# Narrow attentions of a four-layer decoder: outputs of both halves of the heads in one PSUM bank, and a third bank in the ring of the other products

## What was changed

The outputs of both halves of the heads take bank 4, one after the other. Bank 5 joins the ring of the other products in front of banks 6 and 7. In layer 0 banks 0 and 1 still join later, which makes five banks there. No instruction of an engine changes other than the bank it uses and the counts it waits for.

```diff
@@ -1520,7 +1520,7 @@
     def places():
         ring = [0]
 
-        banks = [6, 7]
+        banks = [5, 6, 7]
 
         def misc(key):
             u.add(key, banks[ring[0] % len(banks)])
@@ -1558,7 +1558,7 @@
                 misc(("Y", b))
             b, i = pair(s, V_AT)
             if b is not None and i % 4 == 0:
-                u.add(("O", b, i // 4), 4 + i // 4)
+                u.add(("O", b, i // 4), 4)
             b, i = pair(s, T_AT)
             if b is not None:
                 u.add(("ST", b, 2 * i), 2), u.add(("ST", b, 2 * i + 1), 3)
```

## The computation

```python
# L0: q, k, v have shape (8, 16, 256, 16)
scores = jax.nn.softmax(jnp.einsum('bhse,bhte->bhst', q, k) * scale, axis=-1)
att = jnp.einsum('bhst,bhte->bhse', scores, v)
att = att.transpose(0, 2, 1, 3).reshape(b, s, h * e)
return att @ wo.T + bo
...
x = _layernorm(x + _L0_attn_ref(x, ...), axis=-1)      # narrow
x = _layernorm(x + _L0_xattn_ref(x, ctx_768, ...), axis=-1)
x = _layernorm(x + _L0_ffn_ref(x, ...), axis=-1)
x = _layernorm(x + _L1_attn_ref(x, ...), axis=-1)      # narrow
x = _layernorm(x + _L1_xattn_ref(ctx_768, x, mask_BxS2_bk0, ...), axis=-1)
x = _layernorm(x + _L1_ffn_ref(x, ...), axis=-1)
x = _layernorm(x + _L2_attn_ref(x, ...), axis=-1)      # narrow
...                                                     # six more sublayers, none narrow
```

## Where the time went without the edit

| what | value |
|---|---|
| median of 3 executions | 3550.21 us (3538.72 to 3553.65) |
| profiled execution, its own time | 3552.69 us |
| its span in the profile | 3551.0 us, 59121 instructions |
| busy share of the span | TensorE 90%, VectorE 54%, ScalarE 47%, GpSimd 41% |
| mean granted TensorE clock | 0.96 |
| layer 0, 100 to 125 us: busy of 25 us | TensorE 22.24, VectorE 16.69, ScalarE 13.23 |
| layer 0, 125 to 150 us: busy of 25 us | TensorE 22.33, VectorE 17.98, ScalarE 14.11 |
| layer 1, 1050 to 1075 us: busy of 25 us | TensorE 22.22, VectorE 16.70, ScalarE 14.07 |
| layer 2, 1850 to 1875 us: busy of 25 us | TensorE 22.60, VectorE 13.40, ScalarE 13.80 |

### One profiled run, no edit

The page is one execution under the profiler, slowest core; times in us unless marked ns, Lnnn a source line. Parts: engine busy times, 40 slices in busy tenths (PEclk is TensorE's granted clock), DMA queues, the critical chain, the costliest instruction groups (busy, mean ns, idle before and its releaser), DMA issues. The chain is left out here.

```text
span 3551.0 us, 59121 instructions
## 1 busy us (share of the span) xinstructions
PE 3206.2 (90%) x23178; PEld 2613.3 (74%) x23189; DVE 1933.5 (54%) x4170; ACT 1672.9 (47%) x3797; POOL 1456.2 (41%) x1188
## 2 busy tenths in 40 slices
PE   6887999999788798799898898979998999989997
PEld 4566788888555465699455786858887888879997
DVE  5665222222566465577454564557775566655555
ACT  3553333232265444354354554336665655535554
POOL 2111434434311465376333443033333433328996
PEclk9999999999899899799898999989999999999999
DMA  1001100000000010243000101010000000015673
GB/s 63 2 8 44 54 19 19 36 1 1 22 2 22 1 48 1 70 163 120 28 2 2 44 6 48 1 53 33 1 1 35 6 6 4 1 72 183 222 223 104
DMA packets 53990, 157.12 MB, mean 44 GB/s; under 512 B 13522, under 2 KB 33507, under 8 KB 41301
## 3 DMA queue, kind: packets, MB, share of 16 engines
q1 hardware_dynamic: 49972, 143.10, 11.7%
q0 software_dynamic: 3744, 10.23, 1.0%
HBM read 142.27 MB, written 10.26 MB: 43 GB/s over the span
## 5 line engine op out<-in xcount | busy, mean ns | idle before, releaser
L1263 POOL TENSOR_TENSOR prob<-prob,inv 128x512 f32<-128x512 f32 x320 | 330.7, 1040 | 458.2 <-DVE inv L1304 447.3
L1162 ACT ACTIVATE prob<-bank,nmax 128x256 f32<-128x256 f32 x640 | 297.7, 476 | 201.3 <-DVE nmax L1298 201.3
L2575 DVE TENSOR_TENSOR product<-bank,silu 128x512 f32<-128x512 f32 x128 | 88.6, 692 | 388.3 <-PE bank L2401 332.7
L2530 POOL TENSOR_TENSOR hL<-product,hH 128x512 fp32r<-128x512 f32 x128 | 165.7, 1294 | 321.4 <-ACT hH L2477 321.4
L2469 ACT ACTIVATE silu<-bank 128x512 f32<-128x512 f32 x128 | 76.5, 598 | 367.6 <-PE bank L2401 367.6
L1298 DVE TENSOR_REDUCE nmax<-bank 128x2 f32<-128x512 f32 x320 | 215.1, 685 | 20.4 <-PE bank L1141 16.1
L2162 DVE TENSOR_REDUCE nmax<-bank 128x2 f32<-128x512 f32 x256 | 164.4, 684 | 108.3 <-PE bank L1748 108.3
L2401 PE MATMUL bank<-xH,upH 128*128 128x512 f32 x512 | 201.9, 394 | 6.1 <-POOL upL L2517 6.1
L2401 PE MATMUL bank<-xL,upH 128*128 128x512 f32 x512 | 201.5, 393 | 0.0
L2401 PE MATMUL bank<-xH,upL 128*128 128x512 f32 x512 | 199.7, 390 | 0.0
L1113 PE MATMUL bank<-W,OT 128*128 128x256 f32 x640 | 154.2, 384 | 27.3 <-ACT OT L1155 27.3
(11 more groups left out here) (524 smaller groups left out, 10539.6 us busy)
## 6 DMA issues: line engine op xcount, KB each, us to landing
W<-in_L_ffn_experts SPq DMA_DIRECT2D x80, 1024.0 KB, 5.6
W<-in_L_ffn_experts SPq DMA_DIRECT2D x8, 1536.0 KB, 7.9
slots_y<-W SPq DMA_DIRECT2D x23, 256.0 KB, 6.1
W<-strips SPq DMA_DIRECT2D x4, 768.0 KB, 8.2
W<-in_L_ffn_experts SPq DMA_DIRECT2D x9, 256.0 KB, 4.6
X<-in_x SPq DMA_DIRECT2D x1, 2048.0 KB, 8.4
cs<-in_ctxT SPq DMA_DIRECT2D x16, 128.0 KB, 2.4
W<-in_L_ffn_experts SPq DMA_DIRECT2D x1, 2048.0 KB, 7.4
```

Source lines behind the costliest of these rows:

```text
L1162: ins = nc.scalar.activation(m_.prob[p % 2][:, e * 512 + j * S:e * 512 + (j + 1) * S], bank(key)[:, j * S:(j + 1) * S], ACT.Exp, bias=m_.n ...
L1263: nc.gpsimd.tensor_tensor(pr, pr, m_.inv[:, slot(p, e):slot(p, e) + 2].unsqueeze(2).to_broadcast([P, 2, S]), ALU.mult)\
L2530: nc.gpsimd.tensor_tensor(m_.hL[:, at], m_.product[s % 2][:, :], m_.hH[:, at].bitcast(F32), ALU.subtract).then_inc(g.h_low.sem, 1)
L2575: nc.vector.tensor_tensor(m_.product[s % 2][:, :], bank(("u", s))[:, :], m_.silu[s % 2][:, :], ALU.mult)\
```

## Expected

TensorE was taken to bound the kernel, busy 22 to 23 of every 25 us in the narrow attentions. Waits of 11.5, 13 and 5 us made 30 at most; two thirds, about 20, off gave 3530 us, 8 in 10 between 3510 and 3552.

## Timing with the edit

The edit saved 1.6% of the run time.

The changed kernel takes 3492.18 us (median of 8 executions, 3490.07 to 3493.22) beside 3551.18 us before (median of 8 on the same chip): a ratio of 0.9835, 95% interval 0.9824 to 0.9847.

What follows compares the result with a forecast made beforehand.

Steps and rivals of the forecast that it cites:

- windows and estimates: Narrow attentions: bank waits of 11.5 us in 200 us of the first; estimates of 13 us second, 5 us third.
- The bound of 30 us: Narrow attentions: TensorE's waits for ring banks before lines 1790, 1805 and 1815, 30 us at most over all three.
- a forecast of 5: Third narrow attention (layer 2): TensorE's ring-bank waits, an estimated 5 us.
- The 11.5 us that the forecast had for layer 0: First attention, 200 us: TensorE waits 5.7 us before line 1790, 2.8 before 1805, 3.0 before 1815.
- The discount of a third: Narrow attentions: TensorE running ahead waits more for VectorE's maxima (6.9 us in 200), so two thirds of 30 come off.
- That the merging adds nothing: Outputs in one bank: second half waits for first half's 0.60 us copy, next claim 4 us or more later; adds nothing.
- the tail of layer 0 and the end of layer 1 beside the next attention: First attention's tail, ring of five instead of four, and second's end beside the next attention: almost nothing gained.
- the two fears about the masked attention: Bank 5 interlocks with the next attention's transposes; slow VectorE copies precede urgent claims: about 3570 us; slower by over 0.5%: 0.10.
- the loss of 20 us: Strongest slower case, bank 5 interlock or slow VectorE copies before urgent claims: about 3570 us; slower by over 0.5%: 0.10.

Runs made afterwards that it cites:

- the two kernels without this collision: Values product alone, or output transposes alone, in bank 5 with outputs merged in bank 4, each against the kernel before: 3522.46 and 3522.37 us.

## Afterwards

### Why the prediction was too cautious

The kernel became 59 us faster (ratio 0.9835); 20 us were forecast, with 30 as the most there could be. The main cause of the outcome is the one that was named: with a third bank in the ring, TensorE no longer waits for a copy on ScalarE or VectorE at three places in each batch: the transposes of queries and keys (line 1790), of the attention outputs of eight heads before their division by the row sums (line 1805) and of all outputs after it (line 1815). With only the values product moved to the freed bank the kernel took 3522.46 us, and with only the transposes of the outputs moved there 3522.37, beside 3553.03 before; in the narrow attentions these two gave 30.3 and 22.8 us, and the whole change 54.4. Both the direction and the mechanism were right; the size was too small. From 20 to 59 us the steps are: 10 us of discount that should not have been taken, 6 us from windows and estimates that were too small, 15 us that the idle time of matmuls doesn't show, 3 us elsewhere in the narrow attentions and 5 us outside them.

**The bound of 30 us was summed from the wrong rows.** This is the step that failed most. The forecast took the idle time before the matmuls. Over the whole program that is 43.6 us at the three lines before the change and 7.6 after, 36 less. But matmul ends are modelled, so part of a stall can look busy, and a row of matmuls says too little: in the narrow stretches (20 to 340, 930 to 1128 and 1725 to 1955 us before) TensorE's recorded busy time fell from 647.1 to 626.5 us, for the same work. The weight loads tell the stall better. Rows of the kernel before, waits of the loads from 940 to 1140 us, where the matmuls of the first two lines had 7.3 us (8 times) and 2.9 us (5 times):

```profile
PEld bank L1790 <- DVE W L2182: 9.2, 8, 1.8
...
PEld bank L1805 <- issue: 4.0, 5, 0.8
...
PEld bank L1815 <- ACT qT L1942: 3.5, 5, 0.7
```

They sum to 16.7 us; the stretch from 940 to 1140 us lost 15.4 and the whole narrow part of layer 1 17.3. Note that the second is labelled "issue", as if nothing were waited for, and yet it vanished with the third bank: the releaser is shown only at the matmul of the same line, a copy on ScalarE. Over the whole program the loads of the three lines sat idle 63.6 us before and 12.5 after, 51 less, close to the 54.4 that the narrow attentions lost. The same in layer 2, 1720 to 1920 us before; the sum of 13.5 us stood against a forecast of 5, and this stretch lost 14.5 (15.7 with the rest of the attention):

```profile
PEld bank L1805 <- issue: 7.4, 10, 0.9
...
PEld bank L1790 <- ACT W L1932: 3.4, 7, 0.5
...
PEld bank L1815 <- ACT kT L1942: 2.7, 5, 0.5
```

**The granted clock is no rival for the main part.** In the three narrow stretches TensorE was at the lower clock level for 48.0 us, where it had been for 70.9, so some matmuls also ran faster. But the idle time before all weight loads there fell from 302.2 to 248.9 us, by 53.3 of the 54.4 us, which leaves about 1 us for the clock.

**A window was taken for a stage.** The 11.5 us that the forecast had for layer 0 came from 60 to 260 us. There the wait for the copy of the values occurs 6 times and not 8, since the products of the first two batches lie before 60 us. That left out 2.6 us by the forecast's own measure. The whole layer, with the attention that follows in the same program, lost 21.4.

**The discount of a third was wrong.** The forecast held that a TensorE running ahead would wait more for VectorE's maxima. It waited 6.7 us in 200 us of layer 1 instead of 6.9. In the three narrow stretches the loads of all lines but the three waited 3.0 us less in sum: nothing was refilled. VectorE had slack (busy 16.7 to 18.0 of 25 us in layers 0 and 1, and 13.4 in layer 2, where the forecast said 16 to 18 for all three), and it used it: its own idle time before the maxima, over the two attentions with this form, fell with the stalls, by 27.6 us. First before, then after (the line that tells what VectorE waited for):

```profile
  PE bank L1748: 108.3, 67
```

```profile
  PE bank L1748: 80.7, 64
```

**That the merging adds nothing was right.** With the merging alone the kernel took 3553.2 us beside 3553.03 (ratio 1.0001, 0.9991 to 1.0011), and no output product waited for the copy that frees the shared bank.

**That the tail of layer 0 and the end of layer 1 beside the next attention give almost nothing was right.** They gave 0.2 us (290 to 340 us) and 0.7 us.

**Of the two fears about the masked attention one came true, and it was small.** The forecast's way to a slower kernel was that the attentions would block each other in bank 5, or that the new order of the ring would put slow VectorE copies before urgent claims. The second happened, once, in bank 6 or 7: the query projection of the masked attention needs a bank that VectorE still reads. TensorE waits there 3.08 us once, where before the next product waited 1.06 us. The row after:

```profile
1127.49 3.00 PE L585 MATMUL bank<-W 128*128 128x256 f32 x8 [3.08 <-DVE O L2216]
```

The layer's last part therefore gains only 0.7 us, where the two kernels without this collision gained 2.0 and 3.8. It is far from the loss of 20 us that the forecast had for this case.

**5.6 us of the 59 lie outside the attentions.** They come at the start of layer 1's experts, from a race of two engines that the next-but-one section shows. It went the same way in the profile with the output transposes alone in the free bank and the other way in the other three profiles (outputs merged only, values product alone, layers 0 and 2 only). The eight executions of the changed kernel lie within 3.2 us of each other, so it probably went one way in all of them; whether that follows from the change or from small shifts of time was not settled. The rows that the forecast rested on held nothing of it, so as far as the forecast goes this part of the 59 us is luck.

### What to carry to other kernels

Here the stalls of TensorE for a PSUM bank came back almost in full when the ring got one more bank (loads 51 us less idle, stretches 54 us shorter): TensorE was the bottleneck and its partners had slack. Two accumulators whose copy was already prompt could share one bank at no cost. Sum such stalls from the weight loads' idle time, with the part labelled "issue" if the matmul of the same line names a copy, over the whole stage and each batch in it. A discount for waits that may refill needs a row that shows a partner with little slack; VectorE and ScalarE, busy 53 to 72% of the time in these stages, refilled nothing here.

### What the runs showed of the hardware

A tiny copy on VectorE can take as long as a large GpSimd instruction. At the start of layer 1's experts VectorE copies 128x8 elements twice within SBUF while GpSimd subtracts tensors of 128x2048. GpSimd's instruction and VectorE's in the kernel before:

```profile
1478.03 4.52 POOL L2841 TENSOR_TENSOR upL<-W,upH 128x2048 fp32r<-128x2048 f32 x1 [0.51 <-ACT upH L2790]
```

```profile
1478.02 0.17 DVE L2881 COPY gates<-small 128x8 f32<-128x8 f32 x1
1478.10 4.48 DVE L2882 COPY gates<-small 128x8 f32<-128x8 f32 x1
```

And after:

```profile
1438.78 4.60 POOL L2841 TENSOR_TENSOR upL<-W,upH 128x2048 fp32r<-128x2048 f32 x1 [0.63 <-ACT upH L2790]
```

```profile
1438.65 0.17 DVE L2881 COPY gates<-small 128x8 f32<-128x8 f32 x1
1438.74 0.16 DVE L2882 COPY gates<-small 128x8 f32<-128x8 f32 x1
```

Where the copy starts 0.07 us after GpSimd's instruction it takes 4.48 us, and ends with it; where it starts 0.04 us before, 0.16 us. With the outputs merged only, with the values product moved alone and with the change in layers 0 and 2 only, the first of the two copies was caught instead, for 4.50, 4.51 and 4.49 us, having begun 0.03, 0.02 and 0.05 us after GpSimd's instruction. The matmuls behind (line 2779) waited 4.6 us for VectorE in the kernel before and not at all after. The Trainium skill, SBUF — State Buffer, "Who interferes with whom", states that a copy in a two-port mode and GpSimd exclude each other for a whole instruction, and that whoever issues first blocks the other. The traces agree on who is blocked: in four of them a copy that began 0.02 to 0.07 us after GpSimd's instruction lasted as long as it, and one that began 0.01 or 0.04 us before did not. That the copy runs in a two-port mode no trace shows.

The weight loads of a stalled line show more idle time than its matmuls: 9.2 us against 7.3 for the same 8 waits. The Trainium skill, TensorE: Matmul & The Clock Gate, "Architectural detail: the array is 16× 32×32, not 1× 128×128", states that weight loads can be pulled ahead of matmuls in flight. No run here isolates that as the reason for the difference.
